# Experts stage of a scan, attention and mixture-of-experts kernel: block loops written out, layer norm in steps among the experts, routing interleaved

### Which function is being tuned?

```python
def _moe(x, gate_w, w1, w2, w3):
    xf = x.reshape(-1, H)                      # 4096 tokens, H = 128
    logits = xf @ gate_w.T                     # 8 experts
    rw, sel = jax.lax.top_k(logits, TOP_K)     # TOP_K = 2
    rw = jax.nn.softmax(rw, axis=-1)
    out = jnp.zeros_like(xf)
    for e in range(E):                         # every expert on every token, inner width 256
        we = jnp.sum(jnp.where(sel == e, rw, 0.0), axis=-1)
        h = silu(xf @ w1[e].T) * (xf @ w3[e].T)
        out = out + h @ w2[e].T * we[:, None]
    return out.reshape(B, S, H)
...
h = h + _moe(_rmsnorm(h, ln2_w), gate_w, w1, w2, w3)
...
x = x + _layernorm(h)                          # the last operation
```

### What was edited?

The loops over blocks are written out on all engines, and experts are counted through from 0 to 63 over all blocks. `macc` has two buffers, taken in turn by the blocks. The layer norm and the residual of a block are cut into six steps, of which one follows the `add` in each of six expert turns of the next block; the last block's six come at the end. The offsets that VectorE added to two semaphores at the start are gone: the first waits are left out instead. VectorE does the first `hidden` before the choice of the two largest logits, the second `hidden` between that and the weights; ScalarE takes the two SiLU of the first expert before the exponential that the weights need. The arithmetic is the same.

```diff
@@ -1281,7 +1281,7 @@
         we = sb("we", [P, NT, E])
         gate = sb("gate", [P, 2, TOK])
         hT = sb("hT", [P, 2, NI, TOK])
-        macc = sb("macc", [P, BLK, DIM])
+        macc = sb("macc", [P, 2, BLK, DIM])
         rT_blocks = rT[:].rearrange("p b (n t) -> p (b n) t", t=TOK)
 
         psA = pb("psA", [P, 2, TOK])
...
+        GROUPS = NBLK * E
...
             @block.sync
             def _(sp):
-                with sp.Fori(0, NBLK) as blk:
+                for blk in range(NBLK):
                     sp.wait_ge(out_ready, blk + 1)
-                    sp.dma_start(out_v[:, ds(blk * BLK, BLK), :], xs[:, ds(blk * BLK, BLK), :]).then_inc(stored, 16)
+                    sp.dma_start(out_v[:, blk * BLK:(blk + 1) * BLK, :], xs[:, blk * BLK:(blk + 1) * BLK, :]).then_inc(stored, 16)
...
-                with pool.Fori(0, NBLK) as blk:
+                for blk in range(NBLK):
                     pool_rstd(pool, blk + 1, BLK, var_ready, rstd_ready)
...
             def _(pe):
-                with pe.Fori(0, NBLK) as blk:
-                    def up(e, i):
-                        n = (blk * E + e) * NI + i
-                        pe.wait_ge(h_ready, 1 + n)
+                def up(g):
+
+                    blk, e = g // E, g % E
+                    for i in range(NI):
+                        n = g * NI + i
+                        if g:
+                            pe.wait_ge(h_ready, n - NI + 1)
                         for w, dst in ((w1, psA), (w3, psU)):
                             last = nc.tensor.matmul(dst[:, i, :], w[:, e, i * P:(i + 1) * P], rT_blocks[:, blk, :], start=True, stop=True)
                         last.then_inc(up_done, 1)
 
-                    def down(e):
-                        n = blk * E + e
-                        pe.wait_ge(h_ready, 2 + (n + 1) * NI)
-                        pe.wait_ge(macc_done, 1 + n)
-                        for q in range(BLK):
-                            for i in range(NI):
-                                last = nc.tensor.matmul(psD[:, e % 2, q, :], hT[:, e % 2, i, q * P:(q + 1) * P], w2[:, e, i, :],
-                                                        start=(i == 0), stop=(i == NI - 1))
-                        last.then_inc(down_done, 1)
-
-                    for e in range(E):
+                def down(g):
+
+                    pe.wait_ge(h_ready, (g + 1) * NI)
+                    if g >= 2:
+                        pe.wait_ge(macc_done, g - 1)
+                    for q in range(BLK):
                         for i in range(NI):
-                            up(e, i)
-                        if e:
-                            down(e - 1)
-                    down(E - 1)
+                            last = nc.tensor.matmul(psD[:, g % 2, q, :], hT[:, g % 2, i, q * P:(q + 1) * P], w2[:, g % E, i, :],
+                                                    start=(i == 0), stop=(i == NI - 1))
+                    last.then_inc(down_done, 1)
+
+                for g in range(GROUPS):
+                    up(g)
+                    if g:
+                        down(g - 1)
+                down(GROUPS - 1)
 
             @block.scalar
             def _(act):
-                act.wait_ge(diff_ready, 1)
-                nc.scalar.activation(rw[:, 1, :], den[:], ACT.Exp).then_inc(ratio_ready, 1)
-                with act.Fori(0, NBLK) as blk:
-                    for e in range(E):
-                        for i in range(NI):
-                            n = (blk * E + e) * NI + i
-                            act.wait_ge(up_done, n + 1)
-                            act.wait_ge(h_ready, 1 + n)
-                            nc.scalar.activation(gate[:, i, :], psA[:, i, :], ACT.Silu).then_inc(gate_ready, 1)
+                for g in range(GROUPS):
+                    for i in range(NI):
+                        n = g * NI + i
+                        act.wait_ge(up_done, n + 1)
+                        if g:
+                            act.wait_ge(h_ready, n - NI + 1)
+                        nc.scalar.activation(gate[:, i, :], psA[:, i, :], ACT.Silu).then_inc(gate_ready, 1)
+                    if g == 0:
+                        act.wait_ge(diff_ready, 1)
+                        nc.scalar.activation(rw[:, 1, :], den[:], ACT.Exp).then_inc(ratio_ready, 1)
 
             @block.vector
             def _(dve):
-                dve.wait_ge(const, E)
-
-                dve.sem_inc(h_ready, 2)
-                dve.sem_inc(macc_done, 2)
-
                 ch = Count(dve, vch, 0)
-                for s in range(2):
-                    ch.chain(nc.vector.reduce_max(top[:, s, :], logits[:], AX))
-                    ch.chain(nc.vector.tensor_tensor(eq[:, s], logits[:], top[:, s, :].unsqueeze(2).broadcast_to([P, NT, E]), ALU.is_equal))
-                    ch.chain(nc.vector.tensor_tensor(eq[:, s], eq[:, s], back_b, ALU.mult))
-                    ch.chain(nc.vector.reduce_max(first[:], eq[:, s], AX))
-                    ch.chain(nc.vector.tensor_tensor(eq[:, s], back_b, first[:].unsqueeze(2).broadcast_to([P, NT, E]), ALU.is_equal))
-                    if s == 0:
-                        ch.chain(nc.vector.scalar_tensor_tensor(out=logits[:], in0=eq[:, 0], scalar=-3.0e38, in1=logits[:],
-                                                                op0=ALU.mult, op1=ALU.add))
-                nc.vector.tensor_tensor(den[:], top[:, 1, :], top[:, 0, :], ALU.subtract).then_inc(diff_ready, 1)
-                dve.wait_ge(ratio_ready, 1)
-                ch.chain(nc.vector.tensor_scalar(den[:], rw[:, 1, :], 1.0, None, ALU.add))
-                ch.chain(nc.vector.reciprocal(rw[:, 0, :], den[:]))
-                ch.chain(nc.vector.tensor_tensor(rw[:, 1, :], rw[:, 1, :], rw[:, 0, :], ALU.mult))
-                for s in range(2):
-                    ch.chain(nc.vector.tensor_tensor(eq[:, s], eq[:, s], rw[:, s, :].unsqueeze(2).broadcast_to([P, NT, E]), ALU.mult))
-                ch.chain(nc.vector.tensor_tensor(we[:], eq[:, 0], eq[:, 1], ALU.add))
-                ROUTED = ch.n
-                CH = 6
-
-                def hidden(blk, e):
+
+                def two_largest():
+                    for s in range(2):
+                        ch.chain(nc.vector.reduce_max(top[:, s, :], logits[:], AX))
...
+                    nc.vector.tensor_tensor(den[:], top[:, 1, :], top[:, 0, :], ALU.subtract).then_inc(diff_ready, 1)
+
+                def route_weights():
+                    dve.wait_ge(ratio_ready, 1)
+                    ch.chain(nc.vector.tensor_scalar(den[:], rw[:, 1, :], 1.0, None, ALU.add))
...
+                def hidden(g):
+
                     for i in range(NI):
-                        n = (blk * E + e) * NI + i
+                        n = g * NI + i
                         dve.wait_ge(gate_ready, n + 1)
-                        nc.vector.tensor_tensor(hT[:, e % 2, i, :], gate[:, i, :], psU[:, i, :], ALU.mult).then_inc(h_ready, 1)
-
-                def add(blk, e):
-                    n = blk * E + e
-                    dve.wait_ge(down_done, n + 1)
-                    dve.wait_ge(macc_done, n + 2)
+                        nc.vector.tensor_tensor(hT[:, g % 2, i, :], gate[:, i, :], psU[:, i, :], ALU.mult).then_inc(h_ready, 1)
+
+                def add(g):
+
+                    blk, e = g // E, g % E
+                    dve.wait_ge(down_done, g + 1)
+                    if g:
+                        dve.wait_ge(macc_done, g)
                     for q in range(BLK):
-                        last = nc.vector.scalar_tensor_tensor(out=macc[:, q, :], in0=psD[:, e % 2, q, :],
+                        last = nc.vector.scalar_tensor_tensor(out=macc[:, blk % 2, q, :], in0=psD[:, g % 2, q, :],
                                                               scalar=we[:, blk * BLK + q, e:e + 1],
-                                                              in1=xf[:, blk * BLK + q, :] if e == 0 else macc[:, q, :],
+                                                              in1=xf[:, blk * BLK + q, :] if e == 0 else macc[:, blk % 2, q, :],
                                                               op0=ALU.mult, op1=ALU.add)
                     last.then_inc(macc_done, 1)
 
-                def block_step(blk, last):
-
-                    ch = Count(dve, vch, blk * CH + ROUTED)
-                    for e in range(1, E):
-                        hidden(blk, e)
-                        add(blk, e - 1)
-                    if not last:
-                        hidden(blk + 1, 0)
-                    add(blk, E - 1)
-                    dve.wait_ge(macc_done, 2 + (blk + 1) * E)
-                    centred(ch, macc[:], BLK)
-                    variance(ch, cen[:, 0:BLK, :], BLK, var_ready)
-                    dve.wait_ge(rstd_ready, blk + 1)
-                    ch.chain(nc.vector.tensor_tensor(cen[:, 0:BLK, :], cen[:, 0:BLK, :], bc(rstd, BLK), ALU.mult))
-                    xb = xs[:, ds(blk * BLK, BLK), :]
```

(71 more changed lines are left out.)

### Where does the old version spend its time?

How to read it: one execution, slowest core, us unless ns; L and a number is a source line. 1 busy time by engine, 2 the same in 40 slices (tenths; PEclk the granted TensorE clock), 3 DMA queues, 4 the chain that set the end, 5 groups by cost and what they waited for, 6 DMA issues and landing times. The chain is left out here.

```text
span 2009.9 us, 20994 instructions
## 1 busy us (share of the span) xinstructions
PE 1708.7 (85%) x7504; PEld 714.8 (36%) x7504; DVE 1513.7 (75%) x2307; ACT 956.4 (48%) x1126; POOL 462.7 (23%) x239
## 2 busy tenths in 40 slices
PE   5687777787767635999999999999999789999997
PEld 2232332332322311233333333333332555555554
DVE  1889999999999465888888888888883445545455
ACT  3556347347343120366666666666668322222221
POOL 1556566555666444000000000000000100000000
PEclk9798898999889755799999999999999889999998
DMA  2000000000000022421111111111000000000000
GB/s 61 1 0 0 1 0 0 1 0 0 0 0 0 18 83 76 92 45 25 25 25 25 26 25 25 29 31 29 10 2 1 1 0 6 5 5 5 5 5 10
DMA packets 28674, 35.24 MB, mean 18 GB/s; under 512 B 6824, under 2 KB 14768, under 8 KB 28592
## 3 DMA queue, kind: packets, MB, share of 16 engines
q1 hardware_dynamic: 28592, 34.17, 8.0%
HBM read 25.37 MB, written 8.39 MB: 17 GB/s over the span
## 5 line engine op out<-in xcount | busy, mean ns | idle before, releaser
L1064 DVE TENSOR_REDUCE mpiece<-banks 128x1 f32<-128x512 f32 x1024 | 641.8, 682 | 90.1 <-PE banks L880 84.0
L1004 ACT ACTIVATE probs<-psS 128x1024 f32<-128x1024 f32 x512 | 496.2, 1021 | 274.3 <-PE psS L896 273.9
L880 PE MATMUL banks<-k_stack,q_stack 96*128 96x512 bf16 x1024 | 371.6, 401 | 23.1 <-DVE mpiece L1064 23.1
L326 POOL TENSOR_TENSOR state<-state,cbc 128x1024 f32<-128x1024 f32 x128 | 307.4, 2402 | 229.2 <-DVE state L644 228.4
L896 PE MATMUL psS<-q_stack,k_stack 128*128 128x512 bf16 x1024 | 305.6, 381 | 1.1 <-ACT probs L1004 0.8
L414 PE MATMUL psY<-state,ident 128*128 128x512 f32 x512 | 282.4, 635 | 1.5 <-POOL state L326 1.5
L906 PE MATMUL banks<-probs,vq 128*32 128x512 f32 x2048 | 273.3, 605 | 0.0
L401 PE MATMUL psB<-stack,sel 96*128 96x512 bf16 x256 | 107.8, 422 | 142.5 <-DVE state L644 139.7
L1358 ACT ACTIVATE gate<-psA 128x512 f32<-128x512 f32 x128 | 76.3, 597 | 284.2 <-PE psU L1328 284.2
L880 PEld LDWEIGHTS banks<-k_stack,q_stack 96*128 96x128 bf16 x1024 | 81.6, 97 | 330.1 <-DVE mpiece L1064 267.2
L1392 DVE TENSOR_TENSOR hT<-gate,psU 128x512 f32<-128x512 f32 x128 | 87.2, 687 | 141.6 <-ACT gate L1358 141.5
(11 more groups left out here) (172 smaller groups left out, 1532.2 us busy)
## 6 DMA issues: line engine op xcount, KB each, us to landing
q_stack<-scratch SPq DMA_DIRECT2D x144, 64.0 KB
k_stack<-scratch SPq DMA_DIRECT2D x144, 64.0 KB
scratch<-probs SPq DMA_DIRECT2D x24, 256.0 KB
out<-xs SPq DMA_DIRECT2D x8, 256.0 KB, 2.3
w<-in_w1T SPq DMA_DIRECT2D x1, 1024.0 KB, 11.3
w<-in_w3T SPq DMA_DIRECT2D x1, 1024.0 KB, 14.3
q_stack<-m_parts SPq DMA_DIRECT2D x48, 8.0 KB, 1.8
xs<-in_x SPq DMA_DIRECT2D x1, 512.0 KB
```

Source lines behind the costliest of these rows:

```text
L326: nc.gpsimd.tensor_tensor(state[:, j % STATES, :], state[:, j % STATES, :], cbc[:, n % 2, :], ALU.mult).then_inc(hc_ready, 1)
L880: nc.tensor.matmul(next_slot(), q_stack[0:KM, s, h, q * P:(q + 1) * P], k_stack[0:KM, s, h, half * HB:(half + 1) * HB], start=True, stop=T ...
L1004: nc.scalar.activation(probs[:, u % 2, pair, :], psS[:, pair, :], ACT.Exp, scale=SCALE).then_inc(exp_done, 1)
L1064: nc.vector.reduce_max(mpiece[:, i % 2, n:n + 1], next_slot(), AX).then_inc(slot_emptied, 1)
```

### How fast was the old version?

| | |
|---|---|
| time, median of 3 runs | 2012.39 us (2012.09 to 2017.34) |
| profiled execution: its own time, its span | 2011.78 us, 2009.9 us |
| mean granted TensorE clock | 0.922 |
| TensorE matmul (PE) busy | 1708.7 us (85%) |
| VectorE (DVE) busy | 1513.7 us (75%) |
| ScalarE (ACT) busy | 956.4 us (48%) |
| GpSimd (POOL) busy | 462.7 us (23%) |

### What was expected?

The prediction took TensorE to bound the experts stage. From 2012.4 us it took off 38 us for seven block ends and added 1 us for the start, giving about 1975 us, range 1970 to 1988.

### Did it help?

Faster: a run takes 1.8% less time than it did.

The changed kernel takes 1976.49 us in the median of 4 runs (1975.08 to 1980.6), against 2012.78 us before (2012.09 to 2017.34). The ratio is 0.9818, with a 95% interval of 0.9806 to 0.9831: 36 us less. The forecast was 1975 us, with a range of 1970 to 1988.

A forecast was written before the change was run, and what follows sets the result against it.

The forecast's parts named there:

- Seven block ends at 5.4 us, 38 us in all: Experts stage, block ends: each costs 5.4 us over eight expert turns while VectorE does its norm; 38 us would go.
- the stretch of 3.47 us behind the first pause: TensorE behind a block end's pause: next four products take 3.47 us until 1685.27, clock 0.72, 1.7 us lost.
- With the pause the dip should go too: TensorE behind block ends: without the pause its clock dip goes; if dips stay as frequent, 12 us come back, about 1987.
- VectorE has room for a step in each turn: Expert turn of 5.22 us: VectorE has about 2.5 us of work, a norm step adds at most about 0.9 us.
- The start is even, at most 2 us worse: Start of experts stage: second expert sooner, but TensorE waits for the third and ScalarE switches tables twice; at most 2 us worse.
- the sum: Whole kernel: 2012.4 - 38 + 1 gives about 1975 us.
- The rival, that written-out instructions arrive too slowly,: Experts stage: TensorE waits 0.7 us in each of 64 expert turns, 45 us in all, giving 2020 us; slower: 0.03.

### Why was the prediction right, and where one step of it was not?

The main cause is the layer norm in one piece on VectorE. Before, it stood for 5.8 us between two `hidden` products at each of seven block ends, and TensorE, which bounds the stage, waited 3.75 us for the second of them. Behind six of the seven waits its clock dipped to half speed for about two of its next products of 512 columns (a dip, below), which cost 1.7 us more. With the norm in steps there is no pause, and 61 expert turns (a turn is TensorE's time from one expert's down products to the next one's) take 318.4 us in the trace after instead of 356.7 us. With loops written out, two buffers, the norm in one piece and TensorE's order as before, the kernel took 2012.1 us, no gain at all; with that order and the norm in steps it took 1974.9 us, which is the changed kernel's 1976.5 us within the spread of the runs. With the norm put back in one piece and all else of the change kept it took 1997.9 us, 21 of the 36 us, because the new order of TensorE's products, told below, shortens the pause.

- **Seven block ends at 5.4 us, 38 us in all.** Right: 38.3 us. They hold 7 x 3.75 = 26.2 us of pause and six dips of 1.7 us, 10.1 us in all; behind one of the seven pauses there was none. The table below gives the two kinds, both behind a pause of 3.75 us, by the starts of the following products. The rest, 0.27 us a block, lies at the edges of the pause: the down products ahead of it end 1.95 us behind their start, where without a pause the next product starts after 1.78 us, and the first product behind it takes 0.96 us to the next start instead of 0.86. The prediction called the stretch of 3.47 us behind the first pause four products; it is four matmul records, which are two products. The 1.7 us lost in it are the same either way.

| before, pause ends at | next products start at | time of the two products |
|---|---|---|
| 1681.80 | 1683.67, 1685.27 | 3.47 us at half clock at first (granted 0.72 over 1681 to 1687) |
| 1919.12 | 1920.08, 1920.94 | 1.82 us at full clock |

- **With the pause the dip should go too.** Right: the granted clock from 1660 to 1960 us is 1.00 in the changed kernel, and was 0.97 before. A dip is not certain behind a pause, though. With the norm in one piece and the new order the pauses are 2.44 us, and in one profiled execution one of seven was followed by a dip (in that of another such kernel five of seven were). These two pauses are of the first, TensorE's timeline:

```profile
1679.14 1.76 PE L1333 MATMUL psA<-rT,w 128*128 128x512 f32 x2 [2.44 <-DVE hT L1397]
1680.69 1.91 PE L1333 MATMUL psU<-rT,w 128*128 128x512 f32 x2
1682.39 1.28 PE L1333 MATMUL psA<-rT,w 128*128 128x512 f32 x2
1683.51 1.02 PE L1333 MATMUL psU<-rT,w 128*128 128x512 f32 x2
```

```profile
1725.30 1.13 PE L1333 MATMUL psA<-rT,w 128*128 128x512 f32 x2 [2.44 <-DVE hT L1397]
1726.26 1.02 PE L1333 MATMUL psU<-rT,w 128*128 128x512 f32 x2
1727.12 1.02 PE L1333 MATMUL psA<-rT,w 128*128 128x512 f32 x2
1727.98 1.02 PE L1333 MATMUL psU<-rT,w 128*128 128x512 f32 x2
```

  A step between starts of 0.86 us is the full clock of 2.4 GHz, one of 1.7 us the lower level of 1.2 GHz. The Trainium skill, "TensorE: Matmul & The Clock Gate", section "What's actually happening", says that TensorE's clock is gated to one of these two levels by how busy the engine has lately been, and that the point of the switch varies from run to run. The traces agree: the steps lie at 0.86 or 1.7 us, or between where the clock changed within one, and equal pauses were followed by a dip or by none.

- **VectorE has room for a step in each turn.** Right, and with more to spare than needed: in two pieces, of 3.3 us and 1.4 us, the norm cost nothing either (1977.3 us). Two pieces would have done for six, with the new order of TensorE's products. With the old one the norm of 5.8 us left a pause of 3.75, so there was room for about 2.1 us only, and whether two pieces would do was not tried.

- **The start is even, at most 2 us worse.** This step was mis-sized: the sum took 1 us for it. From the last copy of the router's logits to the second group of down products it is 22.6 us after and was 20.2 us before, 2.4 us more, and the interleaving of the routing costs more than that. With the routing alone put back first the same stretch takes 18.0 us, 4.6 us less, and the kernel took 1971.3 us against 1976.5 (the intervals of the two ratios touch). The cost lies in ScalarE's queue. The exponential that the router's weights need stands between the second SiLU of the first expert and the first of the second, and waits for VectorE's choice of the two largest; behind it comes a table load of 1.28 us. TensorE then waits 4.2 us for the second expert's `hidden`, and its next four products take 6.6 us instead of 3.5. That the start before took 20.2 us and not 18.0 was mostly the clock: its pause of 3.3 us was followed by a dip of 1.7 us, and that of 2.7 us with the routing first in the changed kernel was not. Another 0.5 us is that TensorE now begins 0.8 us behind the logits copy instead of 1.3 us. So the 2.4 us hold some luck: against a start without that dip they would be about 4 us, I estimate from these rows (2.4 + 1.7).

- **What the prediction did not see.** Writing out TensorE's loop also moved a block's last down product behind the next block's first up products. Without the spread norm this alone is worth 20 us: 1992.8 us with the new order and 2012.1 us with the old one, all else equal. With the loops kept and only this order changed, the kernel before took 2000.0 us instead of 2012.4. It shortens the pause from 3.75 to 2.44 us, because the norm begins 1.2 us earlier against TensorE's work. That gives 9 us by itself; in the traces the rest is fewer dips, one behind seven pauses instead of six. The spread norm makes it worthless, so the sum did not suffer.

- **The rival, that written-out instructions arrive too slowly,** is refuted: with loops written out, a second buffer, and the norm, the routing and TensorE's order as before, the kernel took 2012.1 us, a ratio of 0.9995 (0.9985 to 1.0005), and the changed kernel's turn is 5.22 us, to the hundredth that of the loop.

What stays open: the second buffer of sums was kept in all runs with written-out loops, so it was not tried whether the norm in steps can do with one. How long a pause must be for a dip to be sure behind it wasn't settled either, and with the norm in one piece it remains open how much of a difference between two kernels is the number of dips that happened to follow.

### What carries over to other kernels?

When a helper engine does a block's closing work in one piece, look at how far it may fall behind the bounding engine before that one stops; a piece shorter than that room costs nothing, and cutting it in two can give the same as cutting it in six. Price a pause of TensorE with the slower products that can follow it (here 3.75 us of pause were 5.5 us in the trace, a dip and the edges of the pause taken in, on average), and when a loop is written out, compare the order of each engine's instructions at the seam, since the order may change there without a line that says so. When work is interleaved, look at what its waits do to the queue of every engine that it passes through, not only to the one that it was moved on.

### What did the runs show of the hardware?

- Behind pauses of one length TensorE's clock dipped or did not: six of seven behind 3.75 us (and six of seven behind 3.67 us with the loops written out in the old order), four of seven behind 2.73 us, and in two kernels five of seven and one of seven behind 2.44 us. A dip cost 1.5 to 1.7 us, mostly, and 2.5 to 3.1 us in three cases at block ends. Behind the 4.2 us pause at the start, which four of the kernels have, it cost 1.7, 2.8, 3.0 and 3.1 us.
- Hardware loops of eight rounds, with 192 matmul records a round on TensorE, cost nothing that the times show: 2012.05 us written out against 2012.43 us looped, with the same order. The traces show 0.08 us a seam with the old order (pauses of 3.75 against 3.67 us) and 0.29 us with the new one (2.73 against 2.44 us); the looped kernels also have one buffer of sums instead of two, and the two were not told apart.
- ScalarE issued its table load of 1.28 us ahead of the wait of the function that needed it (at 1631.60 us, 5.9 us before the exponential), so that this one was hidden; the load behind the exponential was not.
